# One attention and expert kernel: the block loop written out, and another order up to the first score

## The diff under test

The loop over the blocks is written out on TensorE, VectorE and ScalarE; the sync queue keeps its loop. Ahead of the first score the order is another one. The ones that stand where the maxima come later are set in place by a memset instead of being sent with delta; delta goes to the first group's heads first and to the other twelve later, and is computed behind the first statistics. The first query pieces are sent ahead of the first store. Of the four V projections the first is split around the turning of x, the second follows job 2, and the last and the third come behind the maxima. Job 3 is made ahead of the maxima as a whole. The loads of the fourth group and the store of job 7 come behind the maxima's row. The maximum's high part is written by a second reduction instead of two copies, and the warming matmuls behind the maxima go.

```diff
+V_NEAR = 2
+PRO_USES = 1 + V_NEAR
+USE_V_LAST, USE_ROW, USE_V_LATE, USE_OPEN = (P1_USES + i for i in range(4))
+A_USES = PRO_USES + USE_OPEN + OPEN_EARLY
...
-        dl_parts = sb("dl_parts", [KT, NPART + NJ, P], BF16)
+        dl_parts = sb("dl_parts", [KT, NPART, P], BF16)
...
+            def load_delta(heads, signal):
+                n = heads.stop - heads.start
+                sp.dma_start(k_st[R_DELTA:R_MAX, heads, :], dparts.unsqueeze(1).broadcast_to([NPART, n, SKP])) \
+                    .then_inc(signal, 16)
...
             first_k(0, 0, part_hi)
+            sp.wait_ge(d_chain, 5)
+            sp.dma_start(dparts.rearrange("j (t k) -> t j k", k=P), dl_parts[:, :, :]).then_inc(d_stored, 16)
             first_k(1, 0, part_hi)
-            sp.wait_ge(d_chain, 5)
+            sp.wait_ge(d_stored, 16)
             sp.wait_ge(ones_rows, 1)
-            sp.dma_start(dparts.rearrange("j (t k) -> t j k", k=P), dl_parts[:, :, :]).then_inc(d_stored, 16)
+            load_delta(slice(0, HG), k_delta)
             first_k(0, 1, part_mid)
             first_k(1, 1, part_mid)
-            sp.wait_ge(d_stored, 16)
-            sp.dma_start(k_st[R_DELTA:R_ALL, :, :], dparts.unsqueeze(1).broadcast_to([NPART + NJ, H, SKP])) \
-                .then_inc(k_delta, 16)
             first_k(0, 2, part_lo)
             first_k(1, 2, part_lo)
-            near_q(0, 0, part_hi, 3, q_first)
+            for part, made in enumerate((part_hi, part_mid, part_lo)):
+                near_q(0, part, made, 3, q_first)
             store_job(0)
-            near_q(0, 1, part_mid, 3, q_first)
-            near_q(0, 2, part_lo, 3, q_first)
+            for part, made in enumerate((part_hi, part_mid, part_lo)):
+                near_q(1, part, made, 3, q_loaded[1])
             store_job(1)
-            for part, made in ((0, part_hi), (1, part_mid), (2, part_lo)):
-                near_q(1, part, made, 3, q_loaded[1])
+            load_delta(slice(HG, H), k_delta_rest)
...
             load_k(2)
-            load_k(3)
             store_job(5)
             await_job(5)
             load_q(0, 2)
-            load_q(0, 3)
             store_job(6)
-            store_job(7)
...
-            load_max(0, 0, PRO_USES + P1_USES)
+            load_max(0, 0, PRO_USES + USE_ROW)
+            store_job(7)
             store_job(8)
+            load_k(3)
+            load_q(0, 3)
...
-                link(pool.tensor_scalar(nmr[:, t], nmr[:, t], -1.0, 0.0, ALU.mult, ALU.add))
-                pool.tensor_copy(ve[:, t], rstd[:, t]).then_inc(ln_ready, 1)
+                pool.tensor_scalar(nmr[:, t], nmr[:, t], -1.0, 0.0, ALU.mult, ALU.add).then_inc(ln_ready, 1)
...
+            rstd_of(0)
             delta()
-            for i in range(NB):
+            for i in range(1, NB):
                 rstd_of(i)
...
-            for what, i in (...,
-                            (full, 2), (hi, 2), (mid, 2), (normalise, 1), (normalise, 2),
-                            (full, 3), (hi, 3), (turned_x, 1), (mid, 3), (normalise, 3), (full, 4), (hi, 4), (mid, 4),
-                            (full, 5), (hi, 5), (mid, 5), (full, 6), (hi, 6), (turned_x, 2), (turned_x, 3), (mid, 6),
+            for what, i in (...,
+                            (full, 2), (hi, 2), (mid, 2), (normalise, 1), (full, 3), (hi, 3), (turned_x, 1),
+                            (normalise, 2), (mid, 3), (full, 4), (hi, 4), (normalise, 3), (mid, 4),
+                            (full, 5), (hi, 5), (full, 6), (hi, 6), (mid, 5), (turned_x, 2), (turned_x, 3),
...
-            def project_v(i):
-                w = take()
-                for t in range(TB * i, min(TB * i + TB, KT)):
+            def project_v(i, w, first=0, last=TB):
+                for t in range(TB * i + first, min(TB * i + last, KT)):
...
-            w = take()
+            turn_place, v_place = take(), take()
+            pe.wait_ge(in_wv, 32)
+            project_v(0, v_place, 0, TB // 2)
             for c in range(NC):
-                turn_x(0, w, c)
+                turn_x(0, turn_place, c)
+            project_v(0, v_place, TB // 2, TB)
             pe.wait_ge(in_wq, 16)
             pe.wait_ge(w_free, 1)
             job(2)
-            pe.wait_ge(in_wv, 32)
-            for i in range(V_USES):
-                project_v(i)
+            for i in range(1, V_NEAR):
+                project_v(i, take())
+            job(3)
...
-            for what, i in AUX_PLAN[BETWEEN:]:
+            for what, i in AUX_PLAN[BETWEEN + 1:]:
...
+                    if b == 0:
+                        pe.wait_ge(k_loaded[g], 16 * NPROD)
...
-            pe.wait_ge(aux_free[0], len(AUX_PLAN) // 2)
-            warm_up(WARM_FIRST, st[:, 0, :])
-            turn_max(0, 0, ring(PRO_USES, PRO_PARITY, P1_USES))
-            pe.wait_ge(k_loaded[1], 16 * NPROD)
+            project_v(V_USES - 1, ring(PRO_USES, PRO_PARITY, USE_V_LAST))
+            turn_max(0, 0, ring(PRO_USES, PRO_PARITY, USE_ROW))
+            project_v(V_NEAR, ring(PRO_USES, PRO_PARITY, USE_V_LATE))
+            pe.wait_ge(k_delta_rest, 16)
             for k in range(OPEN_EARLY):
-                warm_up(2, st[:, 0, :])
-                maxima(0, 1, k, ring(PRO_USES, PRO_PARITY, P1_USES + 1 + k), columns=False)
+                maxima(0, 1, k, ring(PRO_USES, PRO_PARITY, USE_OPEN + k), columns=False)
...
-            for g in range(2, G):
-                pe.wait_ge(k_loaded[g], 16 * NPROD)
...
             slot(0, 0)
-            with pe.Fori(0, NB - 1) as b:
+            for b in range(NB - 1):
                 for g in range(1, G):
                     slot(b, g)
                 slot(b + 1, 0)
...
-            dve.memset(dl_parts[:, NPART:NPART + NJ, :], 1.0).then_inc(ones_rows, 1)
+            two_ones = float(np.array([0x3F803F80], np.uint32).view(np.float32)[0])
+            dve.memset(k_st[R_DELTA:P, :, :].rearrange("p h k -> p (h k)").bitcast(F32), two_ones).then_inc(ones_rows, 1)
             dve.memset(v_sb[:, :, :, DK:HSLOT], 0.0).then_inc(v_zeros_set, 1)
+            dve.wait_ge(v_zeros_set, 1)
+            dve.memset(v_sb[:, :, :, DK:DK + 1], 1.0).then_inc(v_ones_set, 1)
             statistics(0)
             statistics(1)
             normalise_x(0)
             rest_of(0)
             rest_of(1)
+            statistics(2)
             lo(0)
             lo(1)
+            dve.wait_ge(in_wv, 32)
+            values(0, await_use())
             rest_of(2)
             lo(2)
-            statistics(2)
...
-                dve.tensor_reduce(negm[:, :], mx[:, :, :], AX.X, ALU.max, negate=True).then_inc(m_chain, 1)
-                dve.wait_ge(m_chain, unit(b, g, 2, 1))
-
-            def max_hi(b, g):
-                dve.tensor_copy(m_hi[:, :], negm[:, :]).then_inc(m_chain, 1)
+                dve.tensor_reduce(negm[:, :], mx[:, :, :], AX.X, ALU.max, negate=True)
+                dve.tensor_reduce(m_parts[:, :, 0, :], mx[:, :, :].rearrange("p (t h) n -> p t h n", h=HG), AX.X, ALU.max,
+                                  negate=True).then_inc(m_chain, 1)
+                dve.wait_ge(m_chain, unit(b, g, 1, 1))
...
+            values(V_USES - 1, ring(PRO_USES, PRO_PARITY, USE_V_LAST))
+            max_rows(0, 0, True, ring(PRO_USES, PRO_PARITY, USE_ROW))
+            values(V_NEAR, ring(PRO_USES, PRO_PARITY, USE_V_LATE))
...
-            with dve.Fori(0, NB - 1) as b:
+            for b in range(NB - 1):
```

More of the change, by code:

```diff
@@ L91 @@
 V_USES = -(-KT // TB)
-PRO_USES = 1 + V_USES
+V_NEAR = 2
+PRO_USES = 1 + V_NEAR
 PRO_PARITY = PRO_USES % 2
-A_USES = PRO_USES + P1_USES + 1 + OPEN_EARLY
+USE_V_LAST, USE_ROW, USE_V_LATE, USE_OPEN = (P1_USES + i for i in range(4))
+A_USES = PRO_USES + USE_OPEN + OPEN_EARLY
+assert V_USES == V_NEAR + 2
 BITS, DIGIT = 30, 3
@@ L200, in slot_order @@
     return out
-WARM_FIRST = 10
 WARM_LAST = {("aT", 0): 3, ("turn", 0): 5, ("proj", 0): 3}
@@ L241, in build @@
         qparts = nc.dram_tensor("qparts", (G, NPART, GR, S), BF16).ap()
-        dparts = nc.dram_tensor("dparts", (NPART + NJ, SKP), BF16).ap()
+        dparts = nc.dram_tensor("dparts", (NPART, SKP), BF16).ap()
         xn_rows = nc.dram_tensor("xn_rows", (S, D), F32).ap()
@@ L277, in build @@
         negm = sb("negm", [P, TB * HG])
-        m_hi = sb("m_hi", [P, TB * HG], BF16)
         m_parts = sb("m_parts", [P, TB, NJ, HG], BF16)
@@ L401, in build @@
         k_delta = sem("k_delta")
+        k_delta_rest = sem("k_delta_rest")
         q_loaded = [sem(f"q_loaded{g}") for g in range(G)]
@@ L873, in _ @@
             for what, i in ((full, 0), (hi, 0), (full, 1), (hi, 1), (turned_near, 0), (mid, 0), (mid, 1),
-                            (full, 2), (hi, 2), (mid, 2), (normalise, 1), (normalise, 2),
-                            (full, 3), (hi, 3), (turned_x, 1), (mid, 3), (normalise, 3), (full, 4), (hi, 4), (mid, 4),
-                            (full, 5), (hi, 5), (mid, 5), (full, 6), (hi, 6), (turned_x, 2), (turned_x, 3), (mid, 6),
```

(42 more changed lines are left out.)

## What the kernel has to compute

```python
x = x + attention(layernorm(x), ctx, ctx, tau, delta)   # x: 1 x 2048 x 256, ctx: 1 x 1601 x 256
x = x + experts(layernorm(x))

def attention(query, key, value, tau, delta):            # H = 16 heads, DK = 16
    q = split_heads(query @ Wq.T + bq)
    k = split_heads(key @ Wk.T + bk)
    v = split_heads(value @ Wv.T + bv)
    scores = einsum('bhqd,bhkd->bhqk', q, k) * tau + delta[:, None, None, :]
    p = softmax(scores / sqrt(DK), axis=-1)
    return merge_heads(einsum('bhqk,bhkd->bhqd', p, v)) @ Wo.T + bo

def experts(x):                                          # E = 8, F = 1024, K = 128
    G, I = top_k(softmax(x @ Wg.T, over experts), K)     # the 128 tokens of each expert
    out = G * (gelu(x[I] @ W1 + b1) @ W2 + b2)
    return zeros.at[I].add(out)
```

## The kernel as it stood

| what | value |
|---|---|
| median of three runs | 819.54 us (817.08 to 822.27) |
| profiled execution | 822.47 us, its span 820.8 us |
| mean granted TensorE clock | 0.962 of full speed |
| TensorE matmul busy | 753.8 us, 92% |
| VectorE busy | 618.7 us, 75% |
| ScalarE busy | 510.5 us, 62% |
| GpSimd busy | 93.1 us, 11% |
| instructions | 25643 |

### Its profile

One profiled execution on the slowest core, in us unless ns is written; L12 is line 12 of the kernel. 1 busy time (PEld: TensorE's weight loads), 2 busy tenths in 40 slices (PEclk: granted clock), 3 DMA queues, 4 the chain that ended last, 5 costly groups with the idle time before them and its releaser, 6 DMA issues.

```text
span 820.8 us, 25643 instructions
## 1 busy us (share of the span) xinstructions
PE 753.8 (92%) x10201; PEld 389.7 (47%) x10201; DVE 618.7 (75%) x919; ACT 510.5 (62%) x979; POOL 93.1 (11%) x122
## 2 busy tenths in 40 slices
PE   7797699999999899999998999999999989448996
PEld 5544344444444444444454444444544424348995
DVE  4687598988898788989886989898888801675441
ACT  3355467787776577777665777776778896101321
POOL 5145500000001000000010000001000000302452
PEclk9999899999999999999999999999999999757998
DMA  8646406000001100000010000000000003960121
GB/s 276 144 101 185 115 2 227 3 21 20 5 22 44 34 3 22 3 22 3 22 54 24 3 22 3 22 22 29 28 2 2 3 2 105 377 235 20 33 33 19
DMA packets 33913, 47.44 MB, mean 58 GB/s; under 512 B 4097, under 2 KB 28365, under 8 KB 33373
## 3 DMA queue, kind: packets, MB, share of 16 engines
q1 hardware_dynamic: 31405, 41.71, 16.6%
q0 software_dynamic: 1536, 2.10, 1.6%
q10 hardware_dynamic: 848, 1.90, 0.7%
HBM read 33.58 MB, written 9.93 MB: 53 GB/s over the span
## 4 chain that ended last, share of the span: by engine, by line
PE 80%; DMA 4%; SPq 4%; DVE 3%; issue 3%; ACT 3%; POOL 1%; ACTq 0%; DVEq 0%; POOLq 0%
PE psum L1056 43%; PE psum L1148 22%; PE psum L1254 4%; PE psum L1264 3%; PE psum L1100 3%; ACT p_ring L901 2%; PE psum L1214 1%; PE psum L1087 1%; PE psum L1093 1%; SPq L539 1%; DMA dl<-in_fside 1%; DMA q_st<-p_ring 1%; SPq L502 1%; PE psum L967 1%; DMA qparts<-p_ring 1%
## 5 line engine op out<-in xcount | busy, mean ns | idle before, releaser
L1369 DVE TENSOR_REDUCE mx<-psum 128x1 f32<-128x802 f32 (+1 forms) x512 | 487.5, 987 | 72.0 <-PE psum L1056 50.9
L901 ACT ACTIVATE p_ring<-psum 128x512 f32<-128x512 f32 x832 | 441.4, 602 | 155.6 <-PE psum L1056 152.1
L1056 PE MATMUL psum<-q_st,k_st 101*32 101x512 bf16 x3328 | 278.5, 384 | 12.6 <-DMA q_st<-m_rows 6.9
L1056 PE MATMUL psum<-k_st,q_st 99*32 99x401 bf16 (+1 forms) x3808 | 248.5, 338 | 5.8 <-issue 5.6
L1148 PE MATMUL psum<-p_ring,v_sb 128*32 128x512 f32 x1664 | 217.6, 596 | 0.0
L1056 PEld LDWEIGHTS psum<-k_st,q_st 99*32 99x32 bf16 x3808 | 94.4, 97 | 151.3 <-DVE mx L1369 53.0
L1056 PEld LDWEIGHTS psum<-q_st,k_st 101*32 101x32 bf16 x3328 | 89.6, 97 | 152.4 <-ACT p_ring L901 102.7
L735 POOL TENSOR_TENSOR ve<-mv,eps_sb 128x2 f32<-128x2 f32 (+1 forms) x10 | 1.9, 193 | 596.8 <-DVE mv L1422 596.7
L947 ACT ACTIVATE hT<-psum,b_sb 128x128 f32<-128x128 f32 x64 | 17.4, 382 | 81.2 <-PE psum L1254 81.2
L1148 PEld LDWEIGHTS psum<-p_ring,v_sb 128*32 128x32 f32 x1664 | 50.0, 111 | 26.4 <-ACT pv_sb L884 3.3
L1396 DVE RECIPROCAL rden<-psum 128x16 f32<-128x16 f32 x16 | 4.1, 258 | 39.6 <-PE psum L1087 39.6
(11 more groups left out here) (153 smaller groups left out, 526.5 us busy)
## 6 DMA issues: line engine op xcount, KB each, us to landing
k_st<-in_w SPq DMA_DIRECT2D x6, 1024.0 KB, 10.9
q_st<-qparts SPq DMA_DIRECT2D x84, 64.0 KB, 2.3
wslot<-in_w SPq DMA_DIRECT2D x4, 1024.0 KB, 8.4
k_st<-kparts SPq DMA_DIRECT2D x18, 208.0 KB, 4.3
qparts<-p_ring SPq DMA_DIRECT2D x6, 384.0 KB, 4.6
x_res<-in_x SPq DMA_DIRECT2D x4, 512.0 KB, 9.0
out_x<-x_res SPq DMA_DIRECT2D x4, 512.0 KB, 3.0
xn_rows<-xn SPq DMA_DIRECT2D x4, 512.0 KB, 3.0
```

The costliest lines, as they stand in the source:

```text
L901: act.activation(p_ring[:, p_place(g, s), hh, :], st[:, ST_PLACE[n], :], ACT.Exp).then_inc(exp_done, 1)
L1056: ins = pe.matmul(place[lo:lo + HSLOT, :], weights[:, lo:lo + HSLOT], moving, start=True, stop=True)
L1369: dve.tensor_reduce(mx[:, t * HG + hh, half:half + 1], w[:, :, 0:HALF[half][1]], AX.XY, ALU.max) \
```

## A guess before measuring

Bound by a serial path of issues, transfers and short VectorE steps up to the first score, then by TensorE in the block loop: 819.5 - 12.7 + 1 - 5.6 = 802 us, between 795 and 811.

## On the chip

| | before | after |
|---|---|---|
| median | 820.75 us (4 runs, 817.08 to 822.27) | 806.57 us (4 runs, 805.86 to 806.98) |
| profiled execution | 822.47 us, span 820.8 us | 805.86 us, span 804.1 us |
| first score | 90.81 us | 84.80 us |
| start of the first slot's copy of its products | 134.3 us | 126.8 us |
| start of the last slot's copy of its products | 692.1 us | 675.5 us |

A forecast was written before the change was run, and what follows sets the result against it.

The forecast's parts named there:

- the sum: Whole kernel: 819.5 - 12.7 + 1 - 5.6 = 802 us, from the first score, later exponentials and the block loop.
- The loop: Block loop: TensorE stands still 2.8 us at each of two back edges; written out, these 5.6 us go.
- the first score: End of the opening serial path: first score expected near 78 us, 12.7 us gained.
- the 1 us set down as lost behind it: Behind the first score: exponentials wait for the later stores, about 1 us lost.
- The rival: Block loop: straight code fetched too slowly, 2.8 us lost in each of twelve slots, about 835 us; slower given 0.03.
- forecast near 34 us: Ahead of the maxima: query pieces no longer queue behind the store and most of delta, expected near 34, 3.5 us gained.
- the 38 forecast: Ahead of the first score: the maxima, with one job less between them, take about 38 us instead of 38.8.
- the memset of ones on VectorE: Ahead of the statistics: 13,312 elements per partition, estimated 11.3 us; statistics start near 15.4 instead of 11.49, delta late too.
- the row's flight: Behind the maxima: the row lands near 77.5 us; two V projections and four early maxima fill that time.
- the casts: Ahead of the maxima's row: two casts of 1.48 and 2.14 us go.

## Looking back

### Why the prediction was right or wrong

The forecast held: 802 us, between 795 and 811, against a measured 806.57 (820.75 before, ratio 0.9837). The main cause of the gain is the loop. Written out alone, with the old order kept, it took the kernel from 821.34 to 810.34 us; 9.0 us of that are the two back edges in its trace. Of the new order, two small parts carry as much as the whole of it: with the fourth group's loads and one store behind the maxima's row as well, the kernel took 805.34 us, and with the second reduction in place of the two casts 803.66. These three parts alone, the loop, the row and the reduction, are as good as the whole change. The rest (V projections behind the maxima, delta in two parts, a fourth job in front, the ones set by a memset) brought no net gain as it stands.

That the sum came as near as it did was in part luck. It forecast 17.3 us; the trace has a lead of 16.6 behind the second edge, but from other terms. The loop gave 9.1 us instead of 5.6; the first score came 6.0 us earlier instead of 12.7; and the 1 us set down as lost behind it, for exponentials that wait for the later stores, was not lost: TensorE waited 0.2 us for ScalarE in the first slot, and the lead grew by 1.5 us there, where the clock no longer fell. That loss is real in the kernel with the loop written out and the row sent first: there ScalarE stood for 2.3 us until stores had landed and TensorE for 1.4 us until ScalarE was done.

The loop was forecast at 5.6 us, two stand-stills of 2.8 us. The mechanism was right, the size too small: each edge cost 4.5 us. The step that failed was to count the idle row of TensorE alone. From 280 to 290 us before, TensorE is busy for 7.17 us of ten at a granted clock of 0.83, so that 1.7 us for the clock come on top of the 2.8; around the second edge, from 435.8 to 445.8 us, it is 7.19 us at 0.83. With the loop written out it is busy throughout at 1.00. And the cost is not TensorE's alone: with only its loop written out the kernel took 817.08 us, because VectorE then stood for 2.4 us at its own edge and TensorE waited 1.4 us for ScalarE, which still had its loop too (that ScalarE stood at its own edge is inferred). The Trainium skill, Runtime: NRT & Kernel Launch, section Instruction fetch mechanics, says that a taken branch to a page not at hand makes the engine wait for that page to be fetched. The stops of TensorE (2.8 us) and VectorE (2.4 us) at their edges agree with that; which part of them is fetching no run here separates.

The rival, that the straight code would be fetched too slowly and cost 2.8 us in each of twelve slots, is not seen: the lead over the kernel before stays at 16.5 to 16.7 us over the slots behind the second edge.

Up to the first score 12.7 us were forecast, a first score near 78 us; it came at 84.80. Of the 6.7 us that it missed by, 3.7 arose ahead of the first maximum, forecast near 34 us and measured at 37.68; the maxima took 1.8 us less than the 38 forecast; and from their end to the first score it took 10.9 us instead of 6. Three steps failed.

First, the memset of ones on VectorE. It was priced at 11.3 us by the time that the row of a smaller one shows (2.83 us for 3,328 elements), with the statistics at 15.4 us and still 3.5 us gained at the first maximum. The statistics started at 18.71, and the first maximum came at 37.68, no earlier than before. The row shows less than the memset takes: with half the elements its end came at 7.87 us, with all of them at 14.79, so 6,656 elements took 6.92 us, 1.04 ns each, where the two rows differ by 5.54 us. The smaller memset's row could have told it: it ended 3.48 us after the instruction ahead of it, four times which is 13.9. The Trainium skill, VectorE: DVE Perf Modes, section Zero memsets can be issued as uint32 (trn2), gives a memset one cycle per element whatever its type. At that page's 0.96 GHz that is an estimated 13.9 us for 13,312 elements, and the trace agrees. And since delta now stands behind the statistics and the sync queue waits for delta ahead of the second key piece, the queue stood for 7.7 us. Shared out with GpSimd, the memset let the statistics start at 11.78 and the first score come at 76.64 us, and the kernel took 798.92 us: the memset on VectorE alone took back 7.7 us of what the order could give. That kernel is also 4.7 us faster than the one with the three parts alone, so the rest of the order is worth something once the memset no longer holds it.

Second, that two V projections and four early maxima would just fill the row's flight. The row was issued at 76.35 us. In the kernel with the three parts alone it was issued at 79.16 and scored from at 81.83, so it was in place within 2.7 us, here by about 79.0 if the flight is the same. The filling ended at 84.80. The 32 maxima end with five that have no work between them, the granted clock fell to 0.73 and 0.59 from 70 to 80 us, and the projections took 7.53 us; with warming matmuls ahead of them 4.75, at a clock of 1.00. Behind them, the copy on VectorE and the four maxima still follow one after the other, another 3.7 us. From the end of the maxima to the first score it took 14.8 us before, 10.9 in the whole change, and 5.7 in the kernel with the three parts alone, which has no projections there.

Third, the casts. The sum let 3.62 us of them go; taken away alone, with the row already sent first, they gave 2.6 us at the first score and 1.7 in the time, which is not clear of the spread of the runs. The 3.62 us were mostly not their own work: in the block loop, with GpSimd idle, each takes 0.16 us. Here they waited for GpSimd, and when they had gone the subtraction behind them waited in their place, 1.39 us instead of 0.16 (see the last section).

What held: in the kernel before, the row waited for the sync queue and not for VectorE. With the loads and the store moved behind it, it went out as soon as it was copied, and 5.0 us of time followed.

What stays open: the loop alone timed 11.0 us less where the edges explain 9.0; the other 2 us lie in the stretch ahead of the first score, which is the same code and yet had its first score at 88.64, 90.57 and 90.81 us in three kernels. V projections behind the maxima, delta in two parts and the fourth job in front were not tried alone.

### What to carry to other kernels

A hardware loop of few turns around long bodies can cost at every back edge, on more than one engine, and more than the idle row of the busiest engine shows (here 4.5 us where the row shows 2.8): measure it as the time between two marks on either side. When a small transfer opens the next stage, look first at what the same queue still has to issue ahead of it. Work moved into a gap must be priced at the gap's clock and with the engine that empties its buffers, and a price taken from a row should be taken from the end of the instruction ahead to its own end. Where two errors can cancel, as here, compare the terms of the sum one by one and not only the total.

### What the hardware showed that was not expected

A VectorE operation of 16 elements per partition can take as long as what GpSimd is doing. In the kernel before, the two casts of the maximum ahead of the first score took 1.48 and 2.14 us and ended at 77.69 and 79.86 us; the 15 later ones of each kind, in the block loop with GpSimd idle, took 0.16 to 0.18 us. The timeline of GpSimd before:

```profile
75.53 2.13 POOL L676 TENSOR_TENSOR p_ring<-p_ring 128x1024 bf16<-128x1024 f32 x1 [1.17 <-ACT p_ring L842]
77.72 2.12 POOL L669 TENSOR_TENSOR p_ring<-p_ring 128x1024 f32<-128x1024 f32 x1
```

These end at 77.66 and 79.84. In the kernel with the loop written out, the row sent first and the casts gone, the subtraction ended at 77.88 us, GpSimd's operation at 75.72 + 2.13 = 77.85, while both reductions ahead of it took 0.17 to 0.19 us beside it; in the whole change GpSimd was idle at that moment, and the subtraction took 0.17. The Trainium skill, SBUF — State Buffer, section Who interferes with whom, says that VectorE and GpSimd share a pair of ports, that copies and casts contend for it when they run in a mode with two ports, and operations with two inputs in SBUF as well, and that reductions never do. The trace agrees: the ends lie within 0.03 us of each other.

The profile's row of a long memset starts late: 11.15 us are shown for 13,312 elements, which at the measured 1.04 ns each are an estimated 13.8 us.
